# Layer 1 of a two-layer masked convolution: the splits' timetable, the homes of the first differences and the output ring are rearranged

**Trace summary.** How to read it: one execution, slowest core, us unless ns; L and a number is a source line. 1 busy time by engine, 2 the same in 40 slices (tenths; PEclk the granted TensorE clock), 3 DMA queues, 4 the chain that set the end, 5 groups by cost and what they waited for, 6 DMA issues and landing times.

```text
span 407.2 us, 6255 instructions; the slowest of 8 cores (403.6 to 407.2 us)
## 1 busy us (share of the span) xinstructions
PE 379.9 (93%) x2332; PEld 247.3 (61%) x2332; DVE 282.7 (69%) x612; ACT 210.5 (52%) x268; POOL 69.0 (17%) x182
## 2 busy tenths in 40 slices
PE   4999999999954999999999999999999989899994
PEld 2895757777732655556555655555566656675684
DVE  2167788457598798999888447244999987853443
ACT  2341945877820776898577741215546653422222
POOL 1220411102000017221433002130000100010123
PEclk9988999999995999999999999999999998999999
DMA  7999999999934997617396000559999995333333
GB/s 214 312 314 317 319 324 322 344 337 325 343 125 72 289 173 174 163 60 233 76 269 172 1 2 0 188 117 206 222 209 200 208 270 184 137 124 150 142 130 105
DMA packets 15806, 80.16 MB, mean 197 GB/s; under 512 B 1952, under 2 KB 4384, under 8 KB 15008
## 3 DMA queue, kind: packets, MB, share of 16 engines
q1 hardware_dynamic: 15776, 79.77, 68.6%
HBM read 61.94 MB, written 34.59 MB: 237 GB/s over the span
## 4 chain that ended last, share of the span: by engine, by line
PE 56%; DMA 18%; DVE 12%; SPq 7%; ACT 3%; issue 3%; POOL 0%; POOLq 0%; DVEq 0%; ACTq 0%
PE psum L1130 39%; DMA big<-xu 18%; PE psum L1266 13%; SPq L558 6%; DVE bn L856 4%; PE psum L1317 2%; PE psum L1287 1%; DVE big L996 1%; DVE store L1101 1%; SPq L567 1%; DVE big L1093 1%; DVE big L1094 1%; ACT big L798 1%; DVE store L996 1%; ACT store L749 0%
## 5 line engine op out<-in xcount | busy, mean ns | idle before, releaser
L1130 PE MATMUL psum<-store,wparts 128*128 128x376 f16 (+21 forms) x804 | 130.2, 320 | 0.0
L1130 PE MATMUL psum<-store,bands 128*128 128x384 f32 (+23 forms) x384 | 118.0, 456 | 4.3 <-POOL store L625 4.3
L1130 PEld LDWEIGHTS psum<-store,wparts 128*128 128x128 f16 x804 | 76.5, 97 | 50.8
L1130 PEld LDWEIGHTS psum<-store,bands 128*128 128x128 f32 x384 | 72.2, 201 | 37.7 <-issue 14.0
L1266 PE MATMUL psum<-store,wparts 128*128 128x336 f16 (+26 forms) x618 | 62.9, 255 | 5.3 <-DVE big L1094 3.8
L798 ACT ACTIVATE big<-psum,sc 128x352 f32<-128x352 f32 (+14 forms) x29 | 20.8, 718 | 73.5 <-PE psum L1266 38.2
L1266 PEld LDWEIGHTS psum<-store,wparts 128*128 128x128 f16 x618 | 43.2, 98 | 20.5 <-issue 6.2
L856 DVE BATCH_NORM_STATS2 bn<-store 128x6 f32<-128x512 f32 (+4 forms) x88 | 43.4, 563 | 14.1 <-POOL store L625 14.1
L856 DVE BATCH_NORM_STATS2 bn<-big 128x6 f32<-128x512 f32 (+1 forms) x48 | 29.5, 680 | 27.7 <-DMA big<-xu 27.6
L718 ACT ACTIVATE store<-store,sc 128x128 f32<-128x128 f32 (+15 forms) x32 | 37.2, 1195 | 13.9 <-DMA store<-xl 13.7
L697 ACT ACTIVATE store<-psum 128x128 f32<-128x128 f32 (+10 forms) x22 | 17.6, 803 | 35.9 <-PE psum L1130 29.2
(11 more groups left out here) (211 smaller groups left out, 407.3 us busy)
## 6 DMA issues: line engine op xcount, KB each, us to landing
big<-xu SPq DMA_DIRECT2D x16, 1023.5 KB, 25.6
out_u<-xu SPq DMA_DIRECT2D x16, 1023.5 KB, 18.2
store<-xl SPq DMA_DIRECT2D x2, 1032.0 KB, 12.5
store<-xl SPq DMA_DIRECT2D x2, 968.0 KB, 26.4
out_l<-big SPq DMA_DIRECT2D x2, 960.0 KB, 10.4
store<-xl SPq DMA_DIRECT2D x2, 904.0 KB, 26.5
store<-xl SPq DMA_DIRECT2D x2, 840.0 KB, 29.1
out_l<-big SPq DMA_DIRECT2D x2, 832.0 KB, 16.7
```

The lines of the kernel that those rows point to most:

```text
L1130: ins = T.matmul(out[:, t:t + cnt, o:o + width], wt, src[:, :, p0:p0 + width], start=b not in seen, stop=last_of[b] == n)
```

**Starting point.**

| | us |
|---|---|
| time, median of 3 runs (range) | 408.32 (408.16 to 409.25) |
| the profiled execution's own time | 409.02 |
| its span on the slowest core, core 6 (all cores: 403.6 to 407.2) | 407.2 |
| busy in the span: TensorE, VectorE, ScalarE, GpSimd | 379.9, 282.7, 210.5, 69.0 |
| first matmul of layer 1 in the chain of waits | 245.0 |

**Task.**

```python
# x: (1, 16, 2048, 2048) float32; weights: (16, 6, 11), one filter a channel
def conv(x, weight):                      # both layers
    mask = tril(ones((H, W), bool))
    xm = where(mask, x, 0)
    y = conv_general_dilated(xm, weight[:, None], (1, 1), padding=((5, 0), (5, 5)), feature_group_count=16)
    return where(mask, y, 0)

def gn(v):                                # 8 groups of two channels: mean and variance over 2*H*W
    return (v - mean) / sqrt(var + 1e-5)

x = x + conv(gn(x), L0_weight)
x = x + conv(gn(x), L1_weight)            # the upper triangle of x comes out as it went in
```

**Patch.** Splits and differences start at step 0 instead of step 3, and VectorE makes the first two chunks' differences ahead of the first eviction. The half differences, which lay in the channel's own first buffer and store chunks, get other homes: those of the first four chunks lie in the fifth large buffer and in the table of the counts and wait for no step of layer 1; the others stay in the channel's first buffer and in its first store chunk and wait for the channel's second or third chunk. The outputs no longer use the fifth buffer; they go round in the edges' buffer (2,156 words) and two large buffers (4,128 words), each stage as long as its step, and each step waits for the stores of just those steps whose place it overlaps. Each store has its own semaphore. The upper copies follow every second step, from step 1 to step 15.

```diff
@@ -172,7 +172,7 @@
 
 
 
-SPLIT_SLOT0 = 3
+SPLIT_SLOT0 = 0
 
 
 def splits_after(s):
@@ -194,18 +194,24 @@
     return sum(p[0] <= s for p in PARTS1)
 
 
-E_AT, _at = {}, {"big": 0, 0: 0, 1: 0}
-for _q in range(FE, NQ):
-    _home = "big" if _q < 8 else 0 if _q < 13 else 1
-    E_AT[_q] = _home, _at[_home]
-    _at[_home] += TPC * nc_of(_q) // 2
-assert all(n <= BIG_WORDS if home == "big" else n <= CHUNK_AT[home + 1] - CHUNK_AT[home] for home, n in _at.items())
+E_HOMES = {"spare": ((0, 5), (1, 5), (0, 6)), "bn": ((1, 6),),
+           (0, "big"): [(0, q) for q in (7, 8, 9, 11, 13)], (1, "big"): [(1, q) for q in (7, 8, 9, 11)],
+           (0, "store"): [(0, q) for q in (10, 12, 14, 15)], (1, "store"): [(1, q) for q in (10, 12, 13, 14, 15)]}
+E_SPACE = {"spare": BIG_WORDS, "bn": 6 * NBN, (0, "big"): BIG_WORDS, (1, "big"): BIG_WORDS, (0, "store"): CHUNK_AT[1], (1, "store"): CHUNK_AT[1]}
+E_AT = {}
+for _home, _cqs in E_HOMES.items():
+    _at = 0
+    for _cq in _cqs:
+        E_AT[_cq] = _home, _at
+        _at += TPC * nc_of(_cq[1]) // 2
+    assert _at <= E_SPACE[_home], (_home, _at)
+assert sorted(E_AT) == sorted(SPLITS)
 
 
 def e_free_after(ch, q):
 
-    home = E_AT[q][0]
-    return STEPS1.index((ch, 1 if home == "big" else home + 2))
+    home = E_AT[ch, q][0]
+    return STEPS1.index((ch, 1 if home[1] == "big" else 2)) if home in ((ch, "big"), (ch, "store")) else None
 
 
 def prep_for(step):
@@ -269,6 +275,21 @@
     return at, after
 
 
+def out_places():
+
+    spaces, at, after, space, p = (EDGE_WORDS, 2 * BIG_WORDS), [], [], 0, 0
+    for k, (_, q) in enumerate(STEPS1):
+        n = TPC * nc_of(q)
+        if p + n > spaces[space]:
+            space, p = 1 - space, 0
+        at.append((space, p, n))
+        after.append([j for j in range(k) if at[j][0] == space and at[j][1] < p + n and p < at[j][1] + at[j][2]])
+        p += n
+    return at, after
+
+
+OUT_AT, OUT_AFTER = out_places()
+
 XS_SPACE = (NBIG - CPG) * BIG_WORDS
 XS_RING, XS_AFTER = ring_places([TPC * nc_of(q) for _, q in FORMS], XS_SPACE)
 
@@ -317,8 +338,8 @@
         bands = sb("bands", [P, 2, CPG, 2, 2, P], F32)
         wcentre = sb("wcentre", [P, CPG, 2, P], F32)
         wparts = sb("wparts", [P, 2, CPG, 2, 2, 2, P], F16)
-        edges_flat = sb("edges", [P, max(CPG * EDGE_AT[NQ], BIG_WORDS)], F32)
-        edges = edges_flat[:, 0:CPG * EDGE_AT[NQ]].rearrange("p (c w) -> p c w", c=CPG)
+        edges_flat = sb("edges", [P, EDGE_WORDS], F32)
+        edges = edges_flat[:, :].rearrange("p (c w) -> p c w", c=CPG)
         edge_parts = sb("edge_parts", [P, CPG, T1_WORDS], F32)
         junk = sb("junk", [P, TPC * NI], BF16)
         c32 = sb("cst", [P, CST_WORDS], F32)
@@ -388,9 +409,10 @@
 
         def e_of(ch, q):
 
-            home, at = E_AT[q]
+            home, at = E_AT[ch, q]
             words = TPC * nc_of(q) // 2
-            v = big[ch][:, at:at + words] if home == "big" else store[ch][:, CHUNK_AT[home] + at:CHUNK_AT[home] + at + words]
+            buf = {"spare": big[NBIG - 1], "bn": bn, (ch, "big"): big[ch], (ch, "store"): store[ch]}[home]
+            v = buf[:, at:at + words]
             return v.bitcast(F16).rearrange("p (h t k) -> p h t k", h=2, t=TPC)
 
         def e_stage(k):
@@ -432,7 +454,8 @@
 
         def out_at(s):
 
-            return (edges_flat, 0) if s % NOUT == 0 else (big_all, (CPG + s % NOUT - 1) * BIG_WORDS)
+            space, at, _ = OUT_AT[s]
+            return (edges_flat, at) if space == 0 else (big_all, CPG * BIG_WORDS + at)
 
         def paired_out(s):
             return out_stage(s).rearrange("p (t two k) -> p t two k", t=TPC, two=2)
@@ -596,13 +619,13 @@
 
             for s, (ch, q) in enumerate(STEPS1):
                 sp.wait_ge(s_fixed, s + 1)
-                sp.dma_start(out_l[ch][:, PLAIN_AT[q]:PLAIN_AT[q + 1]], out_stage(s)).then_inc(s_stored[s % NOUT], 16)
-                if n_upper < NUP and s >= 1:
+                sp.dma_start(out_l[ch][:, PLAIN_AT[q]:PLAIN_AT[q + 1]], out_stage(s)).then_inc(s_stored[s], 16)
+                if n_upper < NUP and s % 2 == 1:
                     store_upper(n_upper)
                     n_upper += 1
             sp.wait_ge(s_upper, 16 * NUP)
-            for k in range(NOUT):
-                sp.wait_ge(s_stored[k], 16 * len(range(k, NS1, NOUT)))
+            for s in range(NS1):
+                sp.wait_ge(s_stored[s], 16)
 
         @block.gpsimd
         def _(pool):
@@ -788,8 +811,9 @@
             for n, (s, t0, t1) in enumerate(PARTS1):
                 ch, q = STEPS1[s]
                 act.wait_ge(s_mm1, n + 1)
-                if s >= NOUT and t0 == 0:
-                    act.wait_ge(s_stored[s % NOUT], 16 * (s // NOUT))
+                if t0 == 0:
+                    for j in OUT_AFTER[s]:
+                        act.wait_ge(s_stored[j], 16)
                 if q < FE:
                     t1 = out_split(s)
                     src, out = ps1(n)[:, 0:t1], tiled(out_stage(s))[:, 0:t1]
@@ -803,7 +827,8 @@
                     if k >= CPG:
                         act.wait_ge(s_flo, k - CPG + 1)
                     A.activation(af_of(*SPLITS[k])[:, 0], paired(raw_of(*SPLITS[k])), ACT.Identity, scale=SZ).then_inc(s_fhi, 1)
-                    act.wait_ge(s_mm1, parts_upto(e_free_after(*SPLITS[k])))
+                    if e_free_after(*SPLITS[k]) is not None:
+                        act.wait_ge(s_mm1, parts_upto(e_free_after(*SPLITS[k])))
                     A.activation(e_of(*SPLITS[k])[:, 0], e_stage(k), ACT.Identity, scale=SZ).then_inc(s_fhi, 1)
 
         @block.vector
@@ -1076,14 +1101,16 @@
                 link(V.tensor_scalar(e[:, :, 0:1], evens(v)[:, :, 0:1], -1.0, None, ALU.mult))
                 V.tensor_tensor(odds(v), odds(v), evens(v), ALU.subtract).then_inc(s_diff, 1)
 
+            for k in splits_after(0):
+                differences(k)
             for n, (s, t0, t1) in enumerate(PARTS1):
                 ch, q = STEPS1[s]
                 if q < FE:
                     m = out_split(s)
                     if m < TPC:
                         dve.wait_ge(s_mm1, n + 1)
-                        if s >= NOUT:
-                            dve.wait_ge(s_stored[s % NOUT], 16 * (s // NOUT))
+                        for j in OUT_AFTER[s]:
+                            dve.wait_ge(s_stored[j], 16)
                         V.tensor_scalar(tiled(out_stage(s))[:, m:], ps1(n)[:, m:], KS1[ch], OB[ch], ALU.mult, ALU.add).then_inc(s_out_v, 1)
                 else:
                     dve.wait_ge(s_mm1, n + 1)
```

More of the change, by code:

```diff
@@ L56 @@
 NBIG = 5
-NOUT = NBIG - CPG + 1
 UP_LAST = 2
@@ L76 @@
 EDGE_AT = {q: sum(PAD + nc_of(k) for k in range(FE, q)) for q in range(FE, NQ + 1)}
+EDGE_WORDS = CPG * EDGE_AT[NQ]
 T1_WORDS = PAD + NI
@@ L544, in conv_kernel @@
         s_fixed = sem("out_fixed")
-        s_stored = [sem(f"out_stored{k}") for k in range(NOUT)]
+        s_stored = [sem(f"out_stored{k}") for k in range(NS1)]
         s_upper = sem("upper_stored")
```

**After the run.** Change in run time: -1.4%.

| | before | after |
|---|---|---|
| time, median of 4 runs (range), us | 408.62 (408.16 to 409.25) | 403.12 (402.97 to 403.27) |
| the profiled execution's own time, us | 409.02 | 403.27 |
| its span on the slowest core, us | 407.2 (core 6) | 401.4 (core 1) |
| busy TensorE, VectorE, ScalarE, us | 379.9, 282.7, 210.5 | 379.0, 283.6, 211.0 |

The ratio is 0.9864, with a 95% interval of 0.9847 to 0.9881: the kernel is 5.5 us faster. The engines do the same work; what went is time in which TensorE stood or ran slowly. Layer 1 begins at nearly the same place, its first matmuls stand at 245.03 us before and 244.62 us after in the chain of waits, and the last unit of matmuls starts at 401.88 and 395.79 us: 156.85 against 151.17 us, so the gain lies between these two points.

A forecast was written before the change was run, and what follows sets the result against it. The prediction took TensorE to set layer 1's pace: 3.85 us of stops plus 1.7 us of lower clock, about 5.5 us, come off, with a few tenths taken back for stalls, giving 403.1 us, between 401.8 and 405.8 us.

The forecast's parts named there:

- The two stops: In layer 1 where the paired steps begin, TensorE's waits of 2.28 and 1.57 us for VectorE vanish: 3.85 us.
- The lower clock: After TensorE's first stop, at 338 to 343 us, the granted clock of 0.66 goes away, saving some 1.7 us.
- the sum of 5.5 us: On layer 1's path, 3.85 us of TensorE stops and 1.7 us of lower clock go, about 5.5 us together.
- VectorE is late because it has been full since 285 us: At the paired steps' start, VectorE lags because splits and differences kept it busy 43.21 of 44 us since 285 us.
- shallow stalls: Small waits in the changed kernel, for which the prediction takes back a few tenths of a us.
- The way to a slower kernel: Two largest splits ahead of VectorE's first evictions and the third step's store wait open two TensorE stops: 410.8 us; chance 0.06.

**Why the time came out as predicted, and which step of the reasoning did not hold.**

The main cause of the gain is that TensorE no longer waits for VectorE where the paired steps begin. The splits start three steps earlier, so the pair that VectorE works on between step 9 and step 10 takes 2.53 us instead of 4.52 us, and the combinations that free TensorE's banks come in time. With the late start put back in the changed kernel, and nothing else, it took 1.0003 of the time before (0.9984 to 1.0022); the whole change took 0.9864.

- **The two stops go, 2.28 + 1.57 = 3.85 us.** Right. No core shows a stop of TensorE between 255 and 362 us after the change.
- **The lower clock goes with them, 5 x 0.34 = 1.7 us.** Right for the slowest core of the profile, where the granted clock was 0.50, the lower of its two levels, from 338 to 341 us. The Trainium skill ("TensorE: Matmul & The Clock Gate", "Part 1: The HAM clock gate") gives the two levels as 1.2 and 2.4 GHz, and rates of 0.50 and 1.00 in this case's trace agree. But the fall is not a fixed part of the stop: before, it came in 5 of 8 cores. In the others TensorE kept its speed and ran into a third stop, so that 2.29 + 0.51 + 0.91 = 3.71 us were lost where the five cores lost 3.85 + 1.7. The time goes by the slowest core, which in this profile was one of the five. From the first matmul of layer 1 in the chain of waits to the last unit, these five took 156.8 to 156.9 us and the other three 155.2 us; after the change all eight take 151.1 to 151.2 us. So the gain is 5.7 us in a core of the one kind and 4.1 us in one of the other, and the sum of 5.5 us holds for the first kind. That the measured 5.5 us meet it is in part luck: in the profile with the late start put back, the slowest core was one that kept its clock.
- **VectorE is late because it has been full since 285 us.** This step failed. Just ahead of the late pair, at the end of the last wide step, VectorE waited 0.41 us for TensorE: there was no backlog. With the last five pairs of splits held back to their old places and VectorE idle for 7.12, 6.48 and 4.49 us ahead of them, the stops stayed (2.31 and 1.58 us) and the kernel took 0.9994 of the time before. What makes the stop is local: a paired step of this size gives TensorE 5.5 us of work with two units in flight, and in that time VectorE has four combinations, 2.3 us, and the pair, 4.5 us. With a pair of 3.86 us in this place the stop was 1.51 us, with 2.53 us it was none. The size of the pair is not all: with the splits starting at step 2, a pair of some 2.5 us two steps later still brought a stop of 0.95 us, as VectorE began it only after the combinations of the unit before. The prediction got the right time by luck in this step, because the same early start that spreads the load also puts smaller pairs at the critical place. A remedy that only emptied VectorE ahead of that pair would have been forecast as a gain, and holding these pairs back, which did that, brought none.
- **A few tenths are lost to shallow stalls.** None showed. TensorE is busy for 25.00 of 25 us (260 to 285 us) and 44.00 of 44 us (285 to 329 us) in the wide steps after as before; VectorE's eviction of step 1 came 6.8 us later than before (266.52 against 259.71 us), and TensorE needed those banks only when it had done step 2; before, the eviction of step 2 began at 269.89 us.
- **The way to a slower kernel: the output ring, and the splits ahead of the first evictions.** Neither opened a stop in the changed kernel, but a slower kernel was near, on another side: the prediction let the sparser copies pass without a term. With the copies put back after every step in the changed kernel, it took 1.0118 of the time before: in the slowest core a store landed after 26.43 us, the stage that takes its place three steps later waited, and TensorE stood for 9.59 us.
Beside the first-matmul-to-last-unit gain of 5.68 us, the medians differ by 5.5 us; the rest is start and tail of two different cores. With the splits starting at step 2 the two stops of 2.46 us should leave about 3.0 us of the gain; the ratio of 0.9949 is 2.1 us (its interval reaches 2.8 us). From the first matmul of layer 1 on its trace fits, 2.65 us longer than after. What the ratio lacks beyond that is not explained; it would fit the two kinds of cores before the change, as the 153.8 us that all eight cores took here are 3.0 us less than the one kind took and 1.4 us less than the other.

**What to carry to other kernels.**

An engine that is late need not be overloaded: look whether it waited just before, and if it did, weigh the work that stands between that wait and the operation that is late, against the time of one step of the pacing engine. Where side work, as the splits here, shrinks from step to step, starting earlier moves the small pieces to the tight place, and the tight place is what has to be sized: all that stands between the pacing engine's unit and the release of its banks. A buffer that is taken away elsewhere must be paid for: shortening the output ring was free only because the transfers that share its DMA queue were thinned out in the same change.

**What the runs showed of the hardware that was not expected.**

The same stop of TensorE does not always have the same price. After a first stop of 2.28 to 2.31 us the granted clock fell to half in 5 of 8 cores of the kernel before, in 4 of 8 with the late start put back, in 6 of 8 with the last five pairs of splits held back to their old places and in 6 of 8 with the sparser copies alone in the kernel before; after one of 1.51 or 1.52 us, with the splits starting at step 2, in none of 8. Two cores of the kernel before, in windows of 10 us (PEclk is the granted clock): the first kept a granted clock of 1.00 after the stop, the second fell to 0.84 on the mean.

```profile
core 4: us, PE busy (x) PEld busy (x) DVE busy (x) ACT busy (x) POOL busy (x), PEclk, DMA share, GB/s
...
336.00:346.00 10.00, 9.48 (x89) 7.16 (x87) 9.38 (x30) 3.67 (x7) 1.17 (x4) 1.00 0.66 238
...
core 5: us, PE busy (x) PEld busy (x) DVE busy (x) ACT busy (x) POOL busy (x), PEclk, DMA share, GB/s
...
336.00:346.00 10.00, 10.00 (x83) 7.37 (x82) 7.88 (x22) 3.67 (x7) 1.17 (x4) 0.84 0.49 168
```

The three cores that kept their speed have the shortest spans of that execution, 403.6, 404.2 and 404.4 us; the five that fell have 405.2 to 407.2 us.
